# Reordered start of a merged projection and attention stage: value weights split earlier, one value job ahead of block 0, stack loads from two queues

**Profile.** How to read it: one execution, slowest core, us unless ns; L and a number is a source line. 1 busy time by engine, 2 the same in 40 slices (tenths; PEclk the granted TensorE clock), 3 DMA queues, 4 the chain that set the end, 5 groups by cost and what they waited for, 6 DMA issues and landing times. The chain is left out here.

```text
span 449.6 us, 5393 instructions; the slowest of 8 cores (442.0 to 449.6 us)
## 1 busy us (share of the span) xinstructions
PE 385.4 (86%) x1859; PEld 275.0 (61%) x1859; DVE 266.0 (59%) x486; ACT 212.8 (47%) x368; POOL 174.1 (39%) x250
## 2 busy tenths in 40 slices
PE   1767999999999887799999999689799999996753
PEld 1555653333333227588888889467588888886542
DVE  4435898788888703544848443544666665676242
ACT  2521234677777683212223130684576667676200
POOL 3424045883554500101302100074275667874400
PEclk9996996999999898778888888778889999999968
DMA  7965230344311104100000020467113444430000
GB/s 206 321 101 104 41 72 3 56 73 72 61 28 40 59 1 152 60 0 0 1 0 0 2 93 1 186 225 226 56 31 158 187 188 187 160 122 0 2 0 23
DMA packets 13739, 37.09 MB, mean 82 GB/s; under 512 B 3036, under 2 KB 3180, under 8 KB 11408
## 3 DMA queue, kind: packets, MB, share of 16 engines
q1 hardware_dynamic: 13424, 36.35, 26.9%
q10 hardware_dynamic: 288, 0.39, 0.6%
HBM read 30.05 MB, written 0.26 MB: 67 GB/s over the span
## 5 line engine op out<-in xcount | busy, mean ns | idle before, releaser
L682 DVE TENSOR_REDUCE negmax<-psum 128x2 f32<-128x1024 f32 x64 | 75.6, 1218 | 20.1 <-PE psum L483 19.5
L925 POOL TENSOR_TENSOR rstdC<-vepsC,neghalf 128x1 f32<-128x1 f32 x16 | 8.8, 552 | 91.7 <-DVE vepsC L1109 91.7
L1387 POOL TENSOR_TENSOR wq_lo<-wq_raw,wq_hi 128x2048 fp32r<-128x2048 f32 x8 | 36.7, 4587 | 14.6 <-ACT wq_hi L1562 14.6
L1387 POOL TENSOR_TENSOR wo_lo<-wo_raw,wo_hi 128x2048 fp32r<-128x2048 f32 x7 | 32.2, 4605 | 25.7 <-ACT wo_hi L1590 25.7
L789 ACT ACTIVATE x_res<-psum 128x512 f32<-128x512 f32 (+1 forms) x56 | 34.0, 663 | 12.6 <-PE psum L501 11.9
L789 ACT ACTIVATE wkv_raw<-psum 128x512 f32<-128x512 f32 (+1 forms) x58 | 33.9, 635 | 10.4 <-PE psum L501 10.1
L1668 DVE TENSOR_TENSOR lat_lo<-psum,lat_hi 64x256 fp32r<-64x256 f32 (+1 forms) x32 | 17.5, 556 | 19.7 <-ACT lat_hi L1580 13.2
L999 PE MATMUL psum<-m_down,qk 128*128 128x512 f32 x96 | 27.4, 441 | 0.0
L1062 ACT ACTIVATE ternary<-psum,tern_scales 128x512 f32<-128x512 f32 (+1 forms) x12 | 7.7, 638 | 39.1 <-PE psum L985 39.1
L1668 DVE TENSOR_TENSOR l_pT_lo<-psum,l_pT_hi 128x512 fp32r<-128x512 f32 (+1 forms) x24 | 13.1, 596 | 21.2 <-ACT l_pT_hi L1602 21.2
L999 PEld LDWEIGHTS psum<-m_down,qk 128*128 128x128 f32 x96 | 20.3, 219 | 3.9
(11 more groups left out here) (272 smaller groups left out, 1065.6 us busy)
## 6 DMA issues: line engine op xcount, KB each, us to landing
wq_raw<-in_wq SPq DMA_DIRECT2D x7, 1024.0 KB, 6.8
wo_raw<-in_wo SPq DMA_DIRECT2D x7, 1024.0 KB, 4.8
m_up<-qk SPq DMA_DIRECT2D x30, 64.0 KB, 2.3
stack<-qk SPq DMA_DIRECT2D x24, 64.0 KB, 2.3
v<-in_x SPq DMA_DIRECT2D x2, 512.0 KB, 5.6
ctx<-in_qkvw SPq DMA_DIRECT2D x1, 1024.0 KB, 9.8
wkv_raw<-in_qkvw SPq DMA_DIRECT2D x1, 1024.0 KB, 13.2
x_res<-in_qkvw SPq DMA_DIRECT2D x1, 1024.0 KB, 17.4
```

Of the source, the lines that this page charges most:

```text
L682: dve.tensor_reduce(negmax[t % 2][:, q, 2 * pair:2 * pair + 2], psum[:, 2 * pair:2 * pair + 2, :], AX_X, ALU.max, negate=True).then_inc(ma ...
L1387: pool.tensor_tensor(flat(lo), flat(raw), flat(hi).bitcast(F32), ALU.subtract).then_inc(sem, 1)
```

**Starting point.**

| what | value |
|---|---|
| median of 3 runs | 450.6 us (450.22 to 451.03) |
| profiled execution, own time | 451.46 us |
| its span, slowest core | 449.6 us (cores 442.0 to 449.6) |
| TensorE busy | 385.4 us (86%) |
| VectorE busy | 266.0 us (59%) |
| ScalarE busy | 212.8 us (47%) |
| GpSimd busy | 174.1 us (39%) |

**Task.**

```python
# x: (2, 512, 512) float32
qkv = x @ attn_qkvw + attn_qkvb                  # x normalised before
q, k, v = ...                                    # (B, 32, 512, 16) each
scores = jnp.einsum('bhqd,bhkd->bhqk', q, k) * scale
probs = jax.nn.softmax(scores, axis=-1)
ctx = jnp.einsum('bhqk,bhkd->bhqd', probs, v)
return ctx @ attn_ow + attn_ob
...
```

**Modification.** The eight head jobs come in another order (q0 k0 q1 k1 q2 q3 k2 k3), and their banks and waits go with it. The first value job runs ahead of block 0; the other three stand in blocks 0 to 2 (before: four in blocks 0 to 3), and the last four head jobs in blocks 3 to 6 (before: 4, 5, 6 and 9). ScalarE splits the value weights between the first and the second eviction (before: after six stack loads). Of the first group's stacks, SyncE sends heads 0 and 2 and ScalarE heads 1 and 3 (before: 0, 1 and 2, 3). Loads of groups 4 to 7 wait for all eight jobs.

```diff
-    HEAD_BANKS = (4, 5, 6, 7, 6, 7, 6, 7)
-    HEADS_IN = {4: 4, 5: 5, 6: 6, 9: 7}
+    Q, K = 0, 1
+    HEADS = ((Q, 0), (K, 0), (Q, 1), (K, 1), (Q, 2), (Q, 3), (K, 2), (K, 3))
+    HEAD_BANKS = (4, 5, 6, 7, 6, 4, 7, 6)
+    HEADS_IN = {3: 4, 4: 5, 5: 6, 6: 7}
     AHEAD = 4
-    VALUES_IN = {t: t for t in range(NT)}
+    VALUES_IN = {0: 1, 1: 2, 2: 3}
...
-                sp.wait_ge(out_lo, 2 * (t // 2 + 1))
+                sp.wait_ge(out_lo, 2 * (t // 2 + 1) if t < SETS else 8)
...
-            load(0, range(0, 2))
+            load(0, (0, 2))
...
-            def heads_half(m, half):
-                n, cols = m % 2, slice(m // 2 * P, (m // 2 + 1) * P)
+            def project_heads(m, half):
+                n, chunk = HEADS[m]
+                cols = slice(chunk * P, (chunk + 1) * P)
                 if half == 0:
-                    pe.wait_ge(wk_lo_ok if n else wq_lo_ok, m // 2 + 1)
+                    pe.wait_ge(wk_lo_ok if n == K else wq_lo_ok, chunk + 1)
                     if m == 4:
                         pe.wait_ge(out_lo, 3)
                     elif m == 5:
+                        pe.wait_ge(v_rows_ok, 3)
+                    elif m == 6:
                         pe.wait_ge(mrow_ok, 1)
-                    elif m == 6:
+                    elif m == 7:
                         pe.wait_ge(out_lo, 5)
-                    elif m == 7:
-                        pe.wait_ge(mrow_ok, 2)
...
                 if n == 0 and h == 0:
                     pe.wait_ge(v_rows_ok, NT)
+                    pe.wait_ge(out_lo, 6)
...
                 if n == 0:
-                    pe.wait_ge(out_lo, 7)
+                    pe.wait_ge(out_lo, 8)
...
-                elif t < 3:
-                    pe.wait_ge(out_lo, 4 + 2 * t)
-                else:
+                elif t == 1:
+                    pe.wait_ge(out_lo, 7)
+                elif t >= 3:
                     pe.wait_ge(normed, t - 2)
...
             for m in range(AHEAD):
-                heads_half(m, 0)
-                heads_half(m, 1)
+                project_heads(m, 0)
+                project_heads(m, 1)
+            project_values(0, 0)
+            project_values(0, 1)
...
             out(0)
+            high_weights(2)
             out(1)
             act.wait_ge(ones_ok, 2)
             act.wait_ge(out_lo, 2)
-            for h in (2, 3):
-                load_head(act, stack_of(0, h), qk, h, stack_in[0][1])
-            high_weights(2)
+            for h in (1, 3):
+                load_head(act, stack_of(0, h), qk, h, stack_in[0][h // 2])
             out(2)
             out(3)
+            value_rows(0)
             for n in STEPS:
...
```

More of the change, by code:

```diff
@@ L453, in heads_half, with project_values @@
                     mm.then_inc(proj, 1)
-            def values_half(t, half):
+            def project_values(t, half):
                 toks = slice(t * P, (t + 1) * P)
@@ L471, in beside @@
                     if n in VALUES_IN:
-                        values_half(VALUES_IN[n], half)
+                        project_values(VALUES_IN[n], half)
                     if n in HEADS_IN:
-                        heads_half(HEADS_IN[n], half)
+                        project_heads(HEADS_IN[n], half)
             def first_scores(n, h):
@@ L613, in out @@
             def out(m):
-                of_k, c = m % 2, m // 2
+                which, c = HEADS[m]
                 dve.wait_ge(out_hi, m + 1)
-                hi, lo = (2, 3) if of_k else (1, 0)
+                hi, lo = (2, 3) if which == K else (1, 0)
                 dve.scalar_tensor_tensor(out=qk[:, lo, c, :], in0=bank[HEAD_BANKS[m]],
-                                         scalar=bias[:, KC + c:KC + c + 1] if of_k else bias_q[:, c:c + 1],
+                                         scalar=bias[:, KC + c:KC + c + 1] if which == K else bias_q[:, c:c + 1],
                                          in1=qk[:, hi, c, :].bitcast(F32), op0=ALU.add,
@@ L768, in out @@
             def out(m):
-                of_k, c = m % 2, m // 2
+                which, c = HEADS[m]
                 act.wait_ge(proj, m + 1)
-                act.activation(qk[:, 2 if of_k else 1, c, :], bank[HEAD_BANKS[m]], ACT.Identity,
-                               bias=bias[:, KC + c:KC + c + 1] if of_k else bias_q[:, c:c + 1]).then_inc(out_hi, 1)
+                act.activation(qk[:, 2 if which == K else 1, c, :], bank[HEAD_BANKS[m]], ACT.Identity,
+                               bias=bias[:, KC + c:KC + c + 1] if which == K else bias_q[:, c:c + 1]).then_inc(out_hi, 1)
             def value_rows(t):
```

**Outcome.** New time over old: 0.9855, so faster.

The changed kernel takes 444.69 us (median of 20 runs), the kernel before 450.78 us in the same runs. The ratio is 0.9855, 95% interval 0.9831 to 0.9879, so the change makes the kernel faster by 1.45%, about 6.5 us. The medians take in executions in a slower state, in which cores show a lower granted clock, and the ratio leaves them out, so the medians differ by only 6.1 us. The profiled execution took 444.55 us, with a span of 442.7 us on its slowest core.

A forecast was written before the change was run, and what follows sets the result against it. The prediction took TensorE as held up rather than busy in the attention stage's first forty microseconds, with VectorE the limit in its fullest stretch. Gains 1 + 3 + 1 = 5 us, 450.6 - 5 = 445.6 us, range 442 to 449.

The forecast's parts named there:

- The order of events at the front: Attention start: weights land about 24.5 us, split ends near 26.4, GpSimd near 31, stack loads begin near 28.
- The front's size: Attention start: block 0's own value job starts near 37.6 us, so only 0 to 2 us gained, 1 as the middle.
- the price of the loads: Stack loads: 5.18 us of issue; first pair about level with before, second pair some 2 us later.
- VectorE's extra 1 us: VectorE's fullest stretch: a job's correction comes earlier, idle time before that stretch shrinks, another 1 us gained.
- One job fewer behind block 0: Last key job leaves block 9, where VectorE idled 3.09 us for the next scores: about 3 us gained.
- That the gain reaches the end: Later blocks repeat a fixed rhythm, so the 5 us gain should reach the end of the kernel.
- The way to a slower end: Value weights land later on slowest core; key eviction, stack loads, block 0 slip 4 us or more; time about 452.

**Why the prediction was right in its time and wrong in two of its three terms.**

The prediction of 445.6 us was 1 us from the measured 444.69. It added up 1 us at the front (the start of the attention), 3 us for one projection job fewer behind block 0, and 1 us for VectorE. By the marks of the stage these came out at 4.6, 2.1 and 0 us. The path was right; one term was far too small, one came to nothing, and a part of the gain, TensorE's clock, was not seen at all. That the errors nearly cancel is luck.

**Main cause.** TensorE was held up twice at the start of the attention: 4.97 us for the first stacks (the rows of each head, which DMAs lay out for the first scores) and then 1.61 us for the low part of the value weights. The change takes both waits away at once: with the value weights split early, a value job (12 matmuls that project the values of 128 tokens) fills the gap (start 31.36 us instead of 37.81), and with the loads paired anew the stacks are there when it ends (34.35). VectorE begins block 1 at 38.39 us instead of 43.01. These are 4.6 of the 6.6 us that are won by block 12; the other 2.1 come between blocks 7 and 12, where one job fewer stands. Neither part carries this alone. The changed kernel with the old pairing had a ratio of 0.9986 (0.9958 to 1.0014) to the kernel before, no gain; with the late split it had 1.0043 (1.0017 to 1.0069), a loss; and the kernel before took no less time with the new pairing alone, 1.0017 (0.9983 to 1.0051), or with the early split alone, 1.0049 (1.0024 to 1.0075). The whole change has 0.9855 (0.9831 to 0.9879). What the value job's place ahead of block 0 adds is not shown by itself: no run had the early split and the new pairing with that job still behind the first scores.

**The order of events at the front: right.** The prediction read from the profile that the weights land at about 24.5 us, that the split ends near 26.4, GpSimd near 31, and that the stack loads start near 28. Measured: 24.73, 26.64, 31.32 and 28.09.

**The front's size, put at 1 us: wrong, it was 4.6.** The step that failed was the price of the loads. The prediction took the 5.18 us for six sends as fixed, so the second pair of stacks had to come 2 us later than before, and block 0's own value job had to start near 37.6 us. Measured, the last of these loads landed at 34.90 us (34.93 before) and that job started at 35.38. The sends are slow only in the old pairing. Both kernels send from two queues, but before, the two sent heads 0 and 2 at the same time, whose rows lie in the same partitions of two stacks; in the new pairing they send heads 0 and 1, which lie in partitions 0 to 47 and 64 to 111. Six sends then take 3.92 us, a load lands in 2.5 us instead of 4.6, and the rate nearly doubles. That it is which loads run together, and not the number of queues, was shown by a run of the changed kernel in which each queue kept a whole pair, as before, but ScalarE's two heads changed places: sends 3.90 us, about 190 GB/s instead of 105, block 1 at 39.74 us instead of 42.53.

The Trainium skill ("SBUF — State Buffer", section "Door 1: The DMA port swizzle") says that a transfer on partitions 0 to 15 reaches four of the sixteen DMA ports of the memory, measured at 104 GB/s with 1 MiB, and that the partition 32 higher lies on the same port and the one 64 higher on another. The trace agrees with that rate: each load has 16 rows, and colliding loads together ran at 88 to 117 GB/s in most slices. By that rule the old pairing also reads from the same ports (heads 0 and 2 lie 32 rows apart in the source); which side sets the rate no run here separates. The same page of the Trainium skill, under "Can I just issue two DMAs to hit both halves?", says no, with 6% gained by a second transfer at partition 64. These small loads from two queues do not bear that out: about 190 GB/s together against 82 to 135 for SyncE's loads alone, and here the measurement decides.

A part of the 4.6 us is the clock, which the prediction left out. Before, TensorE had been idle for 5 us and the first value job ran at a granted clock of 0.56 (35 to 42.6 us), mostly the 1.2 GHz level; after the change it is 1.00. With matmuls put into the gaps of the kernel before, whose results nobody reads, the clock stayed at 1.00 and block 0 became 1.7 us shorter with all the waits for stacks and weights still there. At the end of that kernel the gain did not show beyond the uncertainty (0.9996, 0.9966 to 1.0026).

**VectorE's extra 1 us: wrong, it was nothing.** The prediction let a job's correction on VectorE come earlier and the idle time ahead of VectorE's fullest stretch shrink. From block 1 to block 7 the kernel took 24.03 us before and 24.17 after. VectorE is busy for 20.4 of the 22.4 us from 42.6 to 65 us before and for 21.6 of them after, so it is nearly full either way, and the earlier start is carried through and not enlarged.

**One job fewer behind block 0, put at 3 us: somewhat too large, it was 2.1.** Eight projection jobs stood beside the blocks before and seven after, so block 9 has none. The prediction took VectorE's idle time of 3.09 us before block 10 as the price of that job. Between blocks 7 and 12 the changed kernel gains 2.1 us in the median over the cores. The clock hides a part of it: around block 7 TensorE runs at 1.2 GHz for a stretch that differs from core to core, 3.4 to 6.8 us before and 3.4 to 23.9 after, and why it differs no run here tells. On cores with equal stretches the gain is 2.4 us. The table has the time from the start of block 2 to that of block 12, on the cores of three traces, also of a run of the changed kernel with its last key job back in block 9.

| TensorE at 1.2 GHz | before, eight jobs | seven jobs, one in block 9 | changed, seven jobs |
|---|---|---|---|
| 3.4 us | 40.5 | 39.4 (one core) | 38.1 |
| 6.8 us | 41.6 to 41.9 | 39.3 to 39.8 | 39.2 to 39.4 |

So one job fewer, with the order and the banks that go with it, is worth 1.1 to 2.4 us, and the last job's place the rest, from nothing to 1.3. With that job in block 9 VectorE waited 3.57 to 3.60 us for block 10 on five cores, and yet block 10 began at 75.07 us in the median as in the changed kernel, because block 9 had begun at 69.36 instead of 72.03: idle time ahead of a block is not by itself the price of the work before it. The whole time of that run allows more for the place: its ratio of 0.9927 (0.9892 to 0.9963) is 3.2 us above the changed kernel's 0.9855. On another chip the changed kernel has 0.9874 (0.9831 to 0.9917), whose interval overlaps with that of the run, so this stays open.

**That the gain reaches the end: right.** 6.58 us at block 12, 5.84 at the end of the stage, 6.5 us of the time.

**The way to a slower end, later landing of the weights, did not come about:** they landed for a split at 24.73 us on the slowest core, with 2.27 us of waiting on ScalarE.

**What to carry to other kernels.**

A wait that has two causes in series must lose both: look at what ends second, and expect nothing from removing the first. When two queues send loads at the same time, check which partitions run together, and let them lie in different halves; here the order of two heads within one queue was worth 2.8 us at block 1, with two queues sending either way. An issue time read from a trace is the price of that pairing, and not of the send. When a wait stands behind a piece of work, ask whether the work goes away or only moves: a job moved from block 9 to block 6 took most of its wait along.

**What the runs showed of the hardware.**

Two loads of 64 KB, 16 rows each, sent together by two queues: 4.2 to 4.6 us to land (ScalarE's) and about 105 GB/s on the same partitions, 2.5 us (3.1 with a whole pair on each queue) and about 190 GB/s on different halves, both with DMA engines shown busy for 60% and more of most slices. One queue's loads alone moved 82 to 135 GB/s. A high busy share did not mean a high rate.

The granted clock in the feed-forward stage was not the same for all cores. In the trace of the kernel before, every core's clock was 0.79 to 0.81 from 180 to 240 us, between its two levels, with TensorE busy for 56 us and more of these 60. In the trace of the changed kernel four cores had that clock, three kept 1.00, and one had 0.95. The windows of cores 1 and 2, two neighbours on one die (PE is TensorE's matmuls, PEld its weight loads, DVE VectorE, ACT ScalarE, POOL GpSimd, PEclk the granted clock):

```profile
core 1: us, PE busy (x) PEld busy (x) DVE busy (x) ACT busy (x) POOL busy (x), PEclk, DMA share, GB/s
...
180.00:240.00 60.00, 57.48 (x285) 47.33 (x284) 36.22 (x73) 15.54 (x26) 9.76 (x14) 1.00 0.00 1
...
core 2: us, PE busy (x) PEld busy (x) DVE busy (x) ACT busy (x) POOL busy (x), PEclk, DMA share, GB/s
...
180.00:240.00 60.00, 60.00 (x273) 51.53 (x272) 35.77 (x70) 17.05 (x30) 9.28 (x13) 0.81 0.00 1
```

Their spans were 426.7 and 438.5 us. The time is that of the slowest core, and the four slowest spans (438.5 to 442.7) are those of the four cores at 0.79 to 0.81, so the cores with the higher clock did not set it. Why they kept it, no run here tells.
